# Mixture-of-experts layers on one Trainium2 core: gate and up products with the tokens stationary and 384 weight columns streaming, and their product turned on TensorE

## The chip, the cores and the metric

One core of a Trainium2 chip runs the whole program in one launch. The metric is the device time of one execution in microseconds (us), the median of several runs. "Median of 3 runs" below is from runs without the profiler; the profile is one more execution, taken by the hardware profiler.

## The reference

Four layers are chained on 4096 tokens of width 256, each with a layer norm before it and a residual around it: attention, a mixture of 64 experts, a state-space (Mamba) block, and a small mixture of 8 experts. All of it is f32. The change lies in the second layer alone:

```python
logits = x @ gate_w.T                       # 4096 x 64
topk_w, topk_ids = top_k(softmax(logits), 8)
topk_w = topk_w / (topk_w.sum(-1) + 1e-20)
g = x[rows of expert e] @ w_gate[e].T       # 256 -> 192
u = x[rows of expert e] @ w_up[e].T         # 256 -> 192
h = silu(g) * u
out = h @ w_down[e].T                       # 192 -> 256
y = sum over a token's 8 experts of topk_w * out
```

## The kernel before

The program is a row of stages, each with its own buffers and semaphores, and a barrier of all engines between two. Attention and routing come first; routing writes for each of 320 tiles of 128 slots which expert it belongs to, and for each slot the row that it takes its token from and its weight. Then comes the stage `experts` (from L1139), which the change touches, and after it `combine_scan_in`, which adds up the 8 rows of each token.

In `experts` one loop over t = 0 to 319 runs on each engine, and semaphores tie them together:

- SP (L1187 on) loads the weights of the tile's expert into slot t % 8 of a ring: w_gu, 512 KB (gate, up and the first 128 rows of down), and w_dn, 64 KB. From t = 8 on it waits until `down` of tile t - 8 is done (y_ready).
- POOL (GpSimd) has two indirect DMAs a tile. load_rows(t) (L1202) gathers 128 token rows of 1 KB into a ring of 8, after x_ready of tile t - 8. store_y(t - 10) (L1208) scatters finished rows; it stands behind load_rows(t) in the same queue and waits for y_copied of its tile.
- PE: turn(t) (L1285) transposes the gathered rows, two transposes of 128 columns, into PSUM ps_x. gate_up(t) (L1297) has the weights as the stationary operand and the tokens x_k streaming: 3 groups of 128 outputs, 2 halves of the contraction each, six matmuls of 128 columns, two passes each as f32. So gate and up come out with the features on the partitions. down(t) (L1306, L1307) multiplies h_a and h_b (stationary) with 256 columns of the down weights. The order is turn(t), gate_up(t-1), down(t-2).
- ScalarE: silu(t) in two instructions (L1232, L1233), then copy_y(t-1) (L1239), which scales a finished row by its weight.
- VectorE: copy_x(t) (L1254) moves the turned rows to SBUF; product(t-1) multiplies silu and up in two instructions (L1261, L1262) into h_a and h_b.

PSUM buffers (ps_x, ps_h, ps_y) and x_k, act, h are double: each engine may be one to two tiles away from its neighbour. The order of the work is written out by hand in these loops.

Of the kernel before, what the change touches and what calls it, by code (L numbers as in the profile page):

```python
# [21 lines left out]
ACT = mybir.ActivationFunctionType  # L22
AX_X = mybir.AxisListType.X

P = 128
T = 4096
D = 256
# [1111 lines left out]
def experts(nc, w, xn_dram, meta_dram, tile_expert, tile_row, yt_dram):  # L1139
# [3 lines left out]


    GU = 3 * P
    RING = 8
    with Stage(nc, "exp") as s:
# [5 lines left out]
        x_k = s.sb("x_k", [P, 2, KD, P])  # L1153
        act_a = s.sb("act_a", [P, 2, P])
        act_b = s.sb("act_b", [P, 2, P])
        h_a = s.sb("h_a", [P, 2, P])
        h_b = s.sb("h_b", [P, 2, P])
        y = s.sb("y", [P, RING, D])
# [4 lines left out]
        ps_x = s.ps("ps_x", [P, 2, CH])  # L1163
        ps_h = s.ps("ps_h", [P, 2, CH])
        ps_y = s.ps("ps_y", [P, 2, CH])
        te_loaded = s.sem("te_loaded")
# [4 lines left out]
        gu_ready = s.sem("gu_ready")  # L1171
        silu_ready = s.sem("silu_ready")
        h_ready = s.sem("h_ready")
        y_ready = s.sem("y_ready")
# [7 lines left out]
        with s.block() as block:  # L1182
# [42 lines left out]
            @block.scalar  # L1225
            def _(act):
                def silu(t):
                    u = t % 2
                    act.wait_ge(gu_ready, t + 1)
                    if t >= 2:  # L1230
                        act.wait_ge(h_ready, t - 1)
                    act.activation(act_a[:, u, :], ps_h[:, u, 0:P], ACT.Silu)  # L1232
                    act.activation(act_b[64:P, u, :], ps_h[0:64, u, 2 * P:3 * P], ACT.Silu).then_inc(silu_ready, 1)  # L1233

                def copy_y(t):
                    act.wait_ge(y_ready, t + 1)
                    if t >= RING:
                        act.wait_ge(y_stored[t % RING], 16 * (t // RING))
                    act.activation(y[:, t % RING, :], ps_y[:, t % 2, 0:D], ACT.Identity, scale=weight[:, t:t + 1]).then_inc(y_copied, 1)  # L1239

                act.wait_ge(ids_ready, 3)
                for t in range(SLOT_TILES):
                    silu(t)
                    if t >= 1:
                        copy_y(t - 1)
                copy_y(SLOT_TILES - 1)

            @block.vector
            def _(dve):
# [6 lines left out]
                def product(t):  # L1256
                    u = t % 2
                    dve.wait_ge(silu_ready, t + 1)
                    if t >= 2:
                        dve.wait_ge(y_ready, t - 1)  # L1260
                    dve.tensor_tensor(h_a[:, u, :], act_a[:, u, :], ps_h[:, u, P:2 * P], ALU.mult)  # L1261
                    dve.tensor_tensor(h_b[64:P, u, :], act_b[64:P, u, :], ps_h[64:P, u, 2 * P:3 * P], ALU.mult).then_inc(h_ready, 1)  # L1262

                dve.memset(h_b[0:64, :, :], 0.0).then_inc(upper_zero, 1)
                dve.memset(w_dn[0:64, :, :], 0.0).then_inc(upper_zero, 1)
# [5 lines left out]
                                  ).then_inc(ids_ready, 1)  # L1271
                copy_x(0)
                for t in range(1, SLOT_TILES):
                    copy_x(t)
                    product(t - 1)
                product(SLOT_TILES - 1)

            @block.tensor
            def _(pe):
# [8 lines left out]
                def gate_up(t):  # L1288
                    u, v = t % 2, t % RING
                    pe.wait_ge(w_loaded[v], 32 * (t // RING + 1))  # L1290
                    pe.wait_ge(x_ready, t + 1)
                    if t >= 2:
                        pe.wait_ge(h_ready, t - 1)
                    for m in range(3):
                        for k in range(KD):
                            at = k * GU + m * P
                            mm = pe.matmul(ps_h[:, u, m * P:(m + 1) * P], w_gu[:, v, at:at + P], x_k[:, u, k, :],  # L1297
                                           start=(k == 0), stop=(k == KD - 1))
                    mm.then_inc(gu_ready, 1)

                def down(t):
                    u, v = t % 2, t % RING
                    pe.wait_ge(h_ready, t + 1)
                    if t >= 2:
                        pe.wait_ge(y_copied, t - 1)
                    pe.matmul(ps_y[:, u, 0:D], h_a[:, u, :], w_gu[:, v, KD * GU:KD * GU + D], start=True, stop=False)  # L1306
                    pe.matmul(ps_y[:, u, 0:D], h_b[:, u, :], w_dn[:, v, :], start=False, stop=True).then_inc(y_ready, 1)  # L1307

                pe.wait_ge(te_loaded, 32)
                pe.wait_ge(upper_zero, 2)  # L1310
                pe.wait_ge(meta_loaded, 16 * TILE_BLOCKS)
# [5 lines left out]
                for t in range(SLOT_TILES + 2):  # L1317
                    if t < SLOT_TILES:
                        turn(t)
                    if 1 <= t <= SLOT_TILES:  # L1320
                        gate_up(t - 1)
# [1100 lines left out]
def _layout(inp):  # L2422
# [9 lines left out]

    gu = np.concatenate([gate[:, :P], up[:, :P], gate[:, P:], up[:, P:]], axis=1).transpose(0, 2, 1)
    gu = gu.reshape(EXPERTS, KD, P, 3 * P).transpose(0, 2, 1, 3).reshape(EXPERTS, P, KD * 3 * P)
# [31 lines left out]
```

## Time and profile before

| | us |
|---|---|
| median of 3 runs | 4368.28 (4365.59 to 4369.07) |
| the profiled execution, its own time | 4370.27 |
| its span in the profile | 4368.5 |
| experts' stage, first weight load issued to last store issued | 2044.5 to 2885.7 |
| PE busy over the span | 3790.6 (87%) |
| VectorE (DVE) | 2985.5 (68%) |
| ScalarE (ACT) | 2359.4 (54%) |
| GpSimd (POOL) | 2263.8 (52%) |

The stage is about a fifth of the span. Shares of the whole span say little about it. It is read by windows of time within it, by the groups of instructions of its lines, and by the timeline of single tiles. In a timeline a row merges neighbouring instructions of one line; its first number is the start of the first, its second the time to the end of the last. A matmul's row ends some 0.16 us after its last column has streamed in, so the distance from one start to the next tells how long PE was held. "PEclk" is the granted clock as a share of full speed.

### The profile page before, as it was taken

The page shows a single profiled execution, that of the slowest core. Times are in us where ns is not written, and L with a number is a line of the kernel's source. Part 1 is how long each engine was busy: PE and PEld are TensorE (multiplying, and loading weights), DVE is VectorE, ACT ScalarE, POOL GpSimd, SP SyncE. Part 2 cuts the span into 40 slices and gives each one's busy share as a digit, 9 for nine tenths or more (in the row PEclk, how much of TensorE's full clock was granted, in tenths as well). Part 3 has the DMA queues.
Part 4 walks back from the last instruction along what each step waited for, and adds up shares of the span by engine and source line. Part 5 has one row for each costly group of instructions (what it writes and reads, how often), then busy time and mean ns, then how long its engine had stood idle before and what let it go on. Part 6 is the DMA issues. An engine that isn't in the chain of part 4 may idle for free. (4 is left out here: it accounts for less than half of the span.)

```text
span 4368.5 us, 61372 instructions
## 1 busy us (share of the span) xinstructions
PE 3790.6 (87%) x19899; PEld 1921.3 (44%) x19906; DVE 2985.5 (68%) x3917; ACT 2359.4 (54%) x4824; POOL 2263.8 (52%) x2624
## 2 busy tenths in 40 slices
PE   8699999999999999962999999968677877777699
PEld 2333333333333333311988888843223333332266
DVE  4568788788878878832443333337499999999743
ACT  3477777777777777750443333326444444444243
POOL 2434544544413212305777777778377777777400
PEclk8899999999999999985999999979889989898899
DMA  5632232221222121212999999975211111111000
GB/s 181 193 95 70 74 81 54 83 70 48 57 68 58 38 72 51 52 31 84 340 332 326 326 323 324 301 251 204 68 40 41 46 45 44 44 44 44 26 29 25
DMA packets 239649, 511.41 MB, mean 117 GB/s; under 512 B 48525, under 2 KB 118051, under 8 KB 233100
## 3 DMA queue, kind: packets, MB, share of 16 engines
q1 hardware_dynamic: 195676, 422.92, 30.7%
q0 software_dynamic: 39056, 76.24, 5.8%
q10 hardware_dynamic: 4608, 8.39, 0.5%
q8 instruction: 162, 2.65, 0.3%
q14 instruction: 147, 1.20, 0.1%
HBM read 411.17 MB, written 104.60 MB: 118 GB/s over the span
## 5 line engine op out<-in xcount | busy, mean ns | idle before, releaser
L764 DVE TENSOR_REDUCE attn_part_max<-attn_score_q 128x2 f32<-128x1024 f32 (+1 forms) x1152 | 1297.7, 1161 | 306.2 <-PE attn_score_q L1007 203.7
L906 ACT ACTIVATE attn_prob<-attn_score 128x512 f32<-128x512 f32 (+3 forms) x2304 | 1158.2, 565 | 392.2 <-PE attn_score L1045 388.0
L1045 PE MATMUL attn_score<-attn_q_rows,attn_k_rows 99*128 99x512 bf16 (+3 forms) x2304 | 744.8, 364 | 4.1 <-ACT attn_prob L906 4.1
L1924 POOL TENSOR_TENSOR mb_gain<-mb_dtx,mb_b_row 128x2048 f32<-128x2048 f32 x128 | 579.0, 4526 | 248.8 <-DVE mb_h L1970 219.4
L1970 DVE TENSOR_TENSOR_SCAN mb_h<-mb_decay,mb_last,mb_gain 128x512 f32<-128x512 f32 x512 | 615.3, 1264 | 56.3 <-POOL mb_gain L1924 34.4
L1063 PE MATMUL attn_acc<-attn_prob,attn_v_all 128*32 128x512 f32 (+3 forms) x4608 | 624.2, 569 | 6.7 <-DVE attn_part_max L764 4.1
L1854 ACT ACTIVATE mb_decay<-mb_dt,mb_a_col 128x512 f32<-128x512 f32 x512 | 351.8, 687 | 483.0 <-DVE mb_h L1970 482.8
L1782 PE MATMUL mb_ps_y<-mb_ch,mb_ident 128*128 128x512 f32 x1024 | 544.4, 682 | 3.9 <-DVE mb_ch L1978 3.9
L1007 PE MATMUL attn_score_q<-attn_k_rows,attn_q_rows 96*128 96x512 bf16 x1792 | 534.6, 379 | 10.6 <-DVE attn_v_all L755 6.2
L1045 PEld LDWEIGHTS attn_score<-attn_q_rows,attn_k_rows 99*128 99x128 bf16 x2304 | 216.1, 96 | 649.9 <-ACT attn_prob L906 415.6
L1297 PE MATMUL exp_ps_h<-exp_x_k,exp_w_gu 128*128 128x128 f32 x3840 | 483.5, 276 | 0.0
L1297 PEld LDWEIGHTS exp_ps_h<-exp_x_k,exp_w_gu 128*128 128x128 f32 x3840 | 456.6, 193 | 0.1
L1261 DVE TENSOR_TENSOR exp_h_a<-exp_act_a,exp_ps_h 128x128 f32<-128x128 f32 x320 | 92.2, 288 | 453.4 <-ACT exp_act_b L1233 450.6
L659 POOL TENSOR_SCALAR_AFFINE_SELECT attn_prob<-attn_prob 128x128 f32<-128x128 f32 x512 | 131.5, 294 | 500.8 <-ACT attn_prob L906 500.4
L1208 POOL DMA_INDIRECT y_rows<-exp_y,exp_to_row x320 | 325.5, 1017 | 99.5 <-issue 71.8
L1202 POOL DMA_INDIRECT exp_rows<-x_rows,exp_from_row x320 | 309.7, 968 | 105.5 <-issue 87.6
L1782 PEld LDWEIGHTS mb_ps_y<-mb_ch,mb_ident 128*128 128x128 f32 x1024 | 227.7, 222 | 255.2 <-issue 246.1
L1978 DVE TENSOR_TENSOR mb_ch<-mb_h,mb_ps_c 128x2048 f32<-128x2048 f32 x128 | 292.8, 2287 | 11.4 <-issue 0.4
L1232 ACT ACTIVATE exp_act_a<-exp_ps_h 128x128 f32<-128x128 f32 x320 | 88.8, 278 | 389.7 <-PE exp_ps_h L1297 388.6
L730 POOL DMA_INDIRECT slot_meta<-attn_meta,attn_slot x256 | 250.9, 980 | 67.5 <-issue 54.9
L1774 PE MATMUL mb_ps_c<-mb_c_part,mb_sel 96*128 96x512 bf16 x128 | 54.5, 425 | 248.4 <-DVE mb_ch L1978 246.5
L1007 PEld LDWEIGHTS attn_score_q<-attn_k_rows,attn_q_rows 96*128 96x128 bf16 x1792 | 172.8, 98 | 163.9 <-DVE attn_part_max L764 12.0
(274 smaller groups left out, 4924.5 us busy)
## 6 DMA issues: line engine op xcount, KB each, us to landing
exp_w_gu<-in_gate_up SPq DMA_DIRECT2D x320, 512.0 KB
csin_got<-y_rows SPq DMA_DIRECT2D x32, 1024.0 KB
mb_b_row<-b_rows SPq DMA_DIRECT2D x128, 256.0 KB
exp_w_dn<-in_down SPq DMA_DIRECT2D x320, 64.0 KB
num_rows<-attn_acc_sb SPq DMA_DIRECT2D x128, 128.0 KB
attn_half<-num_rows SPq DMA_DIRECT2D x32, 512.0 KB, 4.7
qk_rows<-qkv_part SPq DMA_DIRECT2D x32, 384.0 KB
attn_q_rows<-qk_rows SPq DMA_DIRECT2D x128, 96.0 KB
```

Of the source, the lines that this page charges most:

```text
L764: dve.tensor_reduce(part_max[:, p % PART_RING, 2 * a:2 * a + 2, q:q + 1], score_q[:, item % 2, :, 0:width], AX_X, ALU.max).then_inc(max_ta ...
L906: act.activation(prob[:, s % 2, r, lo:CH], score[:, item % 3, lo:CH], ACT.Exp, scale=DH ** -0.5).then_inc(score_taken, 1)
L1007: mm = pe.matmul(out, lhs, k_rows[0:ROWS, k0:k0 + CH], start=True, stop=True)
L1045: pe.matmul(score[:, item % 3, lo:CH], k_rows[0:ROWS + 3, k0:k0 + P], q_rows[0:ROWS + 3, p % Q_RING, lo:CH], start=True, stop=True).then_i ...
L1063: mm = pe.matmul(acc[32 * r:32 * r + 32, lo:CH], v_all[:, 4 * q + r, c:c + 32], prob[:, s % 2, r, lo:CH], start=(q == 0 and j > 0), stop=( ...
L1202: pool.indirect_dma_start(out=rows[:, t % RING, :], out_offset=None, in_=xn_dram, in_offset=bass.IndirectOffsetOnAxis(from_row[:, t:t + 1], 0)
L1208: pool.indirect_dma_start(out=yt_dram, out_offset=bass.IndirectOffsetOnAxis(to_row[:, t:t + 1], 0), in_=y[:, t % RING, :], in_offset=None, ...
L1297: mm = pe.matmul(ps_h[:, u, m * P:(m + 1) * P], w_gu[:, v, at:at + P], x_k[:, u, k, :], start=(k == 0), stop=(k == KD - 1))
L1782: mm = pe.matmul(ps_y[:, m, :], ident[:], ch[:, g % 2, m, :], start=(n == 0), stop=(n == NS - 1))
L1854: act.activation(decay[:, i % 2, :], dt[:, c % 2, m, :], ACT.Exp, scale=a_col[:, m, n:n + 1]).then_inc(decay_ready, 1)
L1924: pool.tensor_tensor(gain[:, g % 2], dtx[:, c % 2], b_row[:, g % RING, :].unsqueeze(1).to_broadcast([P, KI, CH]), ALU.mult).then_inc(gain_ ...
L1970: dve.tensor_tensor_scan(h[:, m, :], decay[:, i % 2, :], gain[:, g % 2, m, :], last[:, n, m:m + 1], ALU.mult, ALU.add).then_inc(h_ready, 1)
```

## The change

The tokens x_k become the stationary operand of gate and up, and the weights stream: two matmuls of 384 columns (192 gate, 192 up) for the six of 128. Gate and up now come out with tokens on the partitions, so their product hid has to be turned before down can contract over the features: two transposes (turn_hid) into a new PSUM buffer ps_t, and a copy to SBUF (copy_h). Silu and the product become one instruction each. The second transpose takes columns 64 to 191, so that its upper 64 rows meet the zeroed half of w_dn, and the memset of h_b goes. ScalarE's copy_y runs one tile later in its loop, and the columns of the weights are laid out as [gate, up].

```diff
+        silu = s.sb("silu", [P, 2, FF])
+        hid = s.sb("hid", [P, 2, FF])
+        h_k = s.sb("h_k", [P, 2, 2, P])
...
+        ps_t = s.ps("ps_t", [P, 2, CH])
...
@@ scalar
-                    act.activation(act_a[:, u, :], ps_h[:, u, 0:P], ACT.Silu)
-                    act.activation(act_b[64:P, u, :], ps_h[0:64, u, 2 * P:3 * P], ACT.Silu).then_inc(silu_ready, 1)
+                        act.wait_ge(hid_ready, t - 1)
+                    act.activation(silu[:, u, :], ps_h[:, u, 0:FF], ACT.Silu).then_inc(silu_ready, 1)
...
-                    silu(t)
-                    if t >= 1:
-                        copy_y(t - 1)
+                    make_silu(t)
+                    if t >= 2:
+                        copy_y(t - 2)
+                copy_y(SLOT_TILES - 2)
                 copy_y(SLOT_TILES - 1)
@@ vector
+                        dve.wait_ge(hid_turned, t - 1)
+                    dve.tensor_tensor(hid[:, u, :], silu[:, u, :], ps_h[:, u, FF:2 * FF], ALU.mult).then_inc(hid_ready, 1)
+
+                def copy_h(t):
+                    u = t % 2
+                    dve.wait_ge(hid_turned, t + 1)
+                    if t >= 2:
                         dve.wait_ge(y_ready, t - 1)
-                    dve.tensor_tensor(h_a[:, u, :], act_a[:, u, :], ps_h[:, u, P:2 * P], ALU.mult)
-                    dve.tensor_tensor(h_b[64:P, u, :], act_b[64:P, u, :], ps_h[64:P, u, 2 * P:3 * P], ALU.mult).then_inc(h_ready, 1)
+                    dve.tensor_copy(h_k[:, u].rearrange("p a n -> p (a n)"), ps_t[:, u, 0:2 * P]).then_inc(h_ready, 1)
...
-                copy_x(0)
-                for t in range(1, SLOT_TILES):
-                    copy_x(t)
-                    product(t - 1)
-                product(SLOT_TILES - 1)
+                for t in range(SLOT_TILES + 2):
+                    if t < SLOT_TILES:
+                        copy_x(t)
+                    if t >= 2:
+                        copy_h(t - 2)
+                    if 1 <= t <= SLOT_TILES:
+                        product(t - 1)
@@ tensor
                     if t >= 2:
+                        pe.wait_ge(hid_ready, t - 1)
+                    for k in range(KD):
+                        mm = pe.matmul(ps_h[:, u, 0:GU], x_k[:, u, k, :], w_gu[:, v, k * GU:(k + 1) * GU], start=(k == 0),
+                                       stop=(k == KD - 1))
+                    mm.then_inc(gu_ready, 1)
+
+                def turn_hid(t):
+                    u = t % 2
+                    pe.wait_ge(hid_ready, t + 1)
+                    if t >= 2:
                         pe.wait_ge(h_ready, t - 1)
-                    for m in range(3):
-                        for k in range(KD):
-                            at = k * GU + m * P
-                            mm = pe.matmul(ps_h[:, u, m * P:(m + 1) * P], w_gu[:, v, at:at + P], x_k[:, u, k, :],
-                                           start=(k == 0), stop=(k == KD - 1))
-                    mm.then_inc(gu_ready, 1)
+                    for a in range(2):
+                        mm = pe.transpose(ps_t[:, u, a * P:(a + 1) * P], hid[:, u, a * 64:a * 64 + P], ident[:])
+                    mm.then_inc(hid_turned, 1)
...
-                    pe.matmul(ps_y[:, u, 0:D], h_a[:, u, :], w_gu[:, v, KD * GU:KD * GU + D], start=True, stop=False)
-                    pe.matmul(ps_y[:, u, 0:D], h_b[:, u, :], w_dn[:, v, :], start=False, stop=True).then_inc(y_ready, 1)
+                    pe.matmul(ps_y[:, u, 0:D], h_k[:, u, 0, :], w_gu[:, v, KD * GU:KD * GU + D], start=True, stop=False)
+                    pe.matmul(ps_y[:, u, 0:D], h_k[:, u, 1, :], w_dn[:, v, :], start=False, stop=True).then_inc(y_ready, 1)
...
                 for t in range(SLOT_TILES + 2):
                     if t < SLOT_TILES:
                         turn(t)
+                    if t >= 2:
+                        turn_hid(t - 2)
                     if 1 <= t <= SLOT_TILES:
                         gate_up(t - 1)
                     if t >= 2:
                         down(t - 2)
```

PE's order before, from the first turn of the stage (exp_ps_x is the turned rows, exp_ps_h gate and up, exp_ps_y the result of down):

```order
L1285 MATMUL exp_ps_x<-exp_ident,exp_rows 128x128 x4
L1297 MATMUL exp_ps_h<-exp_x_k,exp_w_gu 128x128 x6
L1285 MATMUL exp_ps_x<-exp_ident,exp_rows 128x128 x2
L1297 MATMUL exp_ps_h<-exp_x_k,exp_w_gu 128x128 x6
L1306 MATMUL exp_ps_y<-exp_w_gu,exp_h_a 128x256
L1307 MATMUL exp_ps_y<-exp_w_dn,exp_h_b 128x256
```

PE's order in the changed kernel, from the same place (exp_ps_t is the turned product):

```order
L1296 MATMUL exp_ps_x<-exp_ident,exp_rows 128x128 x4
L1306 MATMUL exp_ps_h<-exp_w_gu,exp_x_k 128x384 x2
L1296 MATMUL exp_ps_x<-exp_ident,exp_rows 128x128 x2
L1316 MATMUL exp_ps_t<-exp_ident,exp_hid 128x128 x2
L1306 MATMUL exp_ps_h<-exp_w_gu,exp_x_k 128x384 x2
L1324 MATMUL exp_ps_y<-exp_w_gu,exp_h_k 128x256
L1325 MATMUL exp_ps_y<-exp_w_dn,exp_h_k 128x256
```

The turn of tile t - 2's product stands between the turn of tile t's rows and gate_up of tile t - 1. From the end of a tile's gate_up to the turn of its product lie one down and one turn of rows.

ScalarE's order in the changed kernel, at the start of the stage:

```order
L1236 ACT_TABLE_LOAD
L1236 ACTIVATE exp_silu<-exp_ps_h 128x192
L1236 ACTIVATE exp_silu<-exp_ps_h 128x192
L1236 ACTIVATE exp_silu<-exp_ps_h 128x192
L1242 ACTIVATE exp_y<-exp_ps_y,exp_weight 128x256
L1236 ACTIVATE exp_silu<-exp_ps_h 128x192
```

The first copy of a result comes behind the third silu; before, it came behind the second.

## Rows read from the trace of the kernel before

**Rows 1.** Busy time by windows of 100 us in the experts' stage, all engines.
```profile
core 0: us, PE busy (x) PEld busy (x) DVE busy (x) ACT busy (x) POOL busy (x), PEclk, DMA share, GB/s
2060.00:2160.00 100.00, 100.00 (x729) 94.07 (x728) 40.60 (x121) 41.65 (x120) 75.07 (x76) 0.97 0.97 328
...
2460.00:2560.00 100.00, 96.34 (x698) 86.56 (x698) 38.62 (x116) 39.28 (x117) 76.50 (x77) 1.00 0.97 326
2760.00:2860.00 100.00, 93.73 (x674) 83.31 (x673) 37.67 (x113) 38.31 (x114) 76.43 (x77) 1.00 1.00 290
```

**Rows 2.** Groups by line, experts' stage: count, busy us, mean ns, idle before.
```profile
L1208 POOL DMA_INDIRECT y_rows<-exp_y,exp_to_row x320 | 325.5, 1017 | 99.5 <-issue 71.8 <-ACT exp_y L1239 27.7
L1202 POOL DMA_INDIRECT exp_rows<-x_rows,exp_from_row x320 | 309.7, 968 | 105.5 <-issue 87.6 <-DVE exp_x_k L1254 7.9 <-DVE exp_from_row L1270 6.7
...
L1285 PE MATMUL exp_ps_x<-exp_ident,exp_rows 128*128 128x128 f32 x640 | 128.1, 282 | 35.5 <-DMA exp_rows<-x_rows,exp_from_row 32.9 <-DVE exp_h_b L1262 1.5
```

**Rows 3.** Timeline of POOL, loads of tiles 16 and 32: start, duration, instruction.
```profile
2082.35 0.97 POOL L1202 DMA_INDIRECT exp_rows<-x_rows,exp_from_row  x1 [0.30 <-DVE exp_x_k L1254]
...
2123.90 0.97 POOL L1202 DMA_INDIRECT exp_rows<-x_rows,exp_from_row  x1 [0.30 <-issue]
```

**Rows 4.** Timeline of one steady tile, all engines.
```profile
2404.95 0.38 PE L1285 MATMUL exp_ps_x<-exp_ident,exp_rows 128*128 128x128 f32 x2
...
2405.17 1.50 PE L1297 MATMUL exp_ps_h<-exp_x_k,exp_w_gu 128*128 128x128 f32 x12
...
2405.50 0.42 DVE L1254 COPY exp_x_k<-exp_ps_x 128x256 f32<-128x256 f32 x1
...
2406.51 0.60 PE L1306 MATMUL exp_ps_y<-exp_w_gu,exp_h_a 128*128 128x256 f32 x2
2406.71 0.28 ACT L1232 ACTIVATE exp_act_a<-exp_ps_h 128x128 f32<-128x128 f32 x1 [1.08 <-PE exp_ps_h L1297]
...
2407.00 0.27 ACT L1233 ACTIVATE exp_act_b<-exp_ps_h 64x128 f32<-64x128 f32 x1
...
2407.30 0.29 DVE L1261 TENSOR_TENSOR exp_h_a<-exp_act_a,exp_ps_h 128x128 f32<-128x128 f32 x1 [1.38 <-issue]
2407.38 0.38 PE L1285 MATMUL exp_ps_x<-exp_ident,exp_rows 128*128 128x128 f32 x2
```

**Rows 5.** Timeline of the stage's first tiles.
```profile
2063.02 1.28 ACT L1232 ACT_TABLE_LOAD   x1 [85.12 <-PE exp_ps_h L1297]
2063.16 2.66 PE L1297 MATMUL exp_ps_h<-exp_x_k,exp_w_gu 128*128 128x128 f32 x12
...
2065.21 0.29 DVE L1262 TENSOR_TENSOR exp_h_b<-exp_act_b,exp_ps_h 64x128 f32<-64x128 f32 x1
...
2065.56 0.30 PEld L1306 LDWEIGHTS exp_ps_y<-exp_w_gu,exp_h_a 128*128 128x128 f32 x2
...
2066.53 0.38 PE L1285 MATMUL exp_ps_x<-exp_ident,exp_rows 128*128 128x128 f32 x2
```

**Rows 6.** Timeline of PE, turn of tile 16.
```profile
2098.04 0.38 PE L1285 MATMUL exp_ps_x<-exp_ident,exp_rows 128*128 128x128 f32 x2
```

**Rows 7.** Timeline of the last tile: its load, turn, copy and store.
```profile
2869.14 0.97 POOL L1202 DMA_INDIRECT exp_rows<-x_rows,exp_from_row  x1 [0.30 <-issue]
...
2877.07 0.38 PE L1285 MATMUL exp_ps_x<-exp_ident,exp_rows 128*128 128x128 f32 x2
...
2883.44 0.47 ACT L1239 ACTIVATE exp_y<-exp_ps_y,exp_weight 128x256 f32<-128x256 f32 x1 [1.07 <-PE exp_ps_y L1307]
2884.68 0.98 POOL L1208 DMA_INDIRECT y_rows<-exp_y,exp_to_row  x1 [0.56 <-issue]
```

**Rows 8.** Timeline of PE in the last stage, four f32 passes of 512 columns.
```profile
4203.02 1.88 PE L2152 MATMUL small_ps_v<-small_w_v,x_t 128*128 128x512 f32 x4
4204.73 0.59 PE L2168 MATMUL small_ps_o<-small_w_o,small_hid 128*128 128x256 f32 x2
```

**Rows 9.** Groups by line and shape, two of other stages.
```profile
L906 ACT ACTIVATE attn_prob<-attn_score 128x256 f32<-128x256 f32 x128 | 49.3, 385 | 0.0
...
L1558 DVE TENSOR_TENSOR x_t<-x_t,csin_ps_t 128x256 f32<-128x256 f32 x32 | 12.3, 419 | 44.3 <-PE csin_ps_t L1424 44.3
```

More of the change, by code:

```diff
@@ L1153, in experts @@
         x_k = s.sb("x_k", [P, 2, KD, P])
[L1154 to L1157, printed above, removed]
+        silu = s.sb("silu", [P, 2, FF])
+        hid = s.sb("hid", [P, 2, FF])
+        h_k = s.sb("h_k", [P, 2, 2, P])
         y = s.sb("y", [P, RING, D])
@@ L1172, in experts @@
         silu_ready = s.sem("silu_ready")
+        hid_ready = s.sem("hid_ready")
+        hid_turned = s.sem("hid_turned")
         h_ready = s.sem("h_ready")
@@ L1226, in _, with make_silu @@
             def _(act):
-                def silu(t):
+                def make_silu(t):
                     u = t % 2
@@ L1230, in silu @@
                     if t >= 2:
-                        act.wait_ge(h_ready, t - 1)
-                    act.activation(act_a[:, u, :], ps_h[:, u, 0:P], ACT.Silu)
-                    act.activation(act_b[64:P, u, :], ps_h[0:64, u, 2 * P:3 * P], ACT.Silu).then_inc(silu_ready, 1)
+                        act.wait_ge(hid_ready, t - 1)
+                    act.activation(silu[:, u, :], ps_h[:, u, 0:FF], ACT.Silu).then_inc(silu_ready, 1)
                 def copy_y(t):
@@ L1259, in product @@
                     if t >= 2:
+                        dve.wait_ge(hid_turned, t - 1)
[4 more added lines that the diff above has]
+                    if t >= 2:
                         dve.wait_ge(y_ready, t - 1)
-                    dve.tensor_tensor(h_a[:, u, :], act_a[:, u, :], ps_h[:, u, P:2 * P], ALU.mult)
-                    dve.tensor_tensor(h_b[64:P, u, :], act_b[64:P, u, :], ps_h[64:P, u, 2 * P:3 * P], ALU.mult).then_inc(h_ready, 1)
-                dve.memset(h_b[0:64, :, :], 0.0).then_inc(upper_zero, 1)
+                    dve.tensor_copy(h_k[:, u].rearrange("p a n -> p (a n)"), ps_t[:, u, 0:2 * P]).then_inc(h_ready, 1)
                 dve.memset(w_dn[0:64, :, :], 0.0).then_inc(upper_zero, 1)
@@ L1305, in down @@
                         pe.wait_ge(y_copied, t - 1)
-                    pe.matmul(ps_y[:, u, 0:D], h_a[:, u, :], w_gu[:, v, KD * GU:KD * GU + D], start=True, stop=False)
-                    pe.matmul(ps_y[:, u, 0:D], h_b[:, u, :], w_dn[:, v, :], start=False, stop=True).then_inc(y_ready, 1)
+                    pe.matmul(ps_y[:, u, 0:D], h_k[:, u, 0, :], w_gu[:, v, KD * GU:KD * GU + D], start=True, stop=False)
+                    pe.matmul(ps_y[:, u, 0:D], h_k[:, u, 1, :], w_dn[:, v, :], start=False, stop=True).then_inc(y_ready, 1)
                 pe.wait_ge(te_loaded, 32)
-                pe.wait_ge(upper_zero, 2)
+                pe.wait_ge(upper_zero, 1)
                 pe.wait_ge(meta_loaded, 16 * TILE_BLOCKS)
@@ L2431, in _layout @@
     gate, up, dn = (f(f"L0_ffn_w_{n}") for n in ("gate", "up", "down"))
-    gu = np.concatenate([gate[:, :P], up[:, :P], gate[:, P:], up[:, P:]], axis=1).transpose(0, 2, 1)
+    gu = np.concatenate([gate, up], axis=1).transpose(0, 2, 1)
     gu = gu.reshape(EXPERTS, KD, P, 3 * P).transpose(0, 2, 1, 3).reshape(EXPERTS, P, KD * 3 * P)
```

## The prediction

> **What bounds the kernel now.** The change touches one stage, the experts'. I read the stage by windows first, then its groups of instructions, then the timeline of one tile, then its first and last microseconds. The windows show three resources near full [rows 1]: PE 100, 96 and 94% busy at a granted clock of 0.97 to 1.00, POOL 75 to 77%, DMA 97 to 100%. Busy shares alone do not say which one sets the pace.
>
> POOL does. Its two indirect DMA instructions per tile last 968 and 1017 ns [rows 2], and about 0.30 us lies before each, put down to "issue": it waits for nothing. 16 loads after 2082.35 us comes the load at 2123.90 [rows 3], 2.597 us a tile. The two durations and two gaps make 2.59. POOL's total is 635 us of work and 205 us of gaps [rows 2], 640 instructions x 0.30 = 192 of them unavoidable, so it really waited for some 13 us, mostly before its first load and for the last tiles. The stage is as long as POOL's row of instructions.
>
> PE is faster than that, by little. In one tile [rows 4] the two turns of the rows start at 2404.95, the 12 gate and up passes at 2405.17, the four down passes at 2406.51, the next turns at 2407.38: 0.22 + 1.34 + 0.87 us. When PE has everything, 13 tiles take from 2066.53 [rows 5] to 2098.04 [rows 6] (turns of tiles 3 and 16): 2.424 us a tile. At tile 16 PE is 15.7 us behind POOL (load 2082.35 [rows 3]). By gaining 0.17 us a tile it closes that, and then waits for gathered rows: 32.9 us on the matmuls of the turns [rows 2]; at the last tile it is only 7.9 us behind (load 2869.14, matmul 2877.07 [rows 7]). This catching up is why PE's slow start costs the stage nothing today.
>
> **The change part by part.**
>
> *Gate and up.* Now 12 passes of 128 columns (6 matmuls of f32, two passes each), 1.34 us, 0.112 each. After: 4 passes of 384 columns. No such f32 pass stands in the trace with its spacing clean, but its neighbours do: 256 columns take 0.217 (four from 2406.51 to 2407.38 [rows 4]), 512 columns 0.4275 (four from 4203.02 to 4204.73 [rows 8]). Passes go by columns, so 384 are 0.322 and four 1.29 us. Saved: 0.05 us a tile. The bounds are 4 x 0.217 = 0.87 and 4 x 0.4275 = 1.71; I take the middle, since 384 lies midway and 128, 256 and 512 stand in proportion.
>
> The Trainium skill ("TensorE: Matmul & The Clock Gate", section Back-to-back issue gap) speaks of a sustained spacing of about 81 ns at 128 columns and 131 ns at 512, set by weight loads as much as by columns. By it 12 narrow passes would be dear and 4 wide ones cheap, and PE would gain several tenths of a microsecond a tile. This trace does not agree: 112 and 428 ns, a ratio of 3.8 for four times the columns.
>
> *Turning the product.* Two transposes of 128 columns more, one pass each as those of the rows: +0.22 us a tile. PE's cycle becomes 2.424 - 0.05 + 0.22 = 2.594 us. That is POOL's 2.597 within what I can read, so PE can no longer catch up.
>
> *The new wait.* PE's order is turn(t), turn_hid(t-2), gate_up(t-1), down(t-2). Call E the moment when the last gate and up pass of a tile has streamed (2406.51 in rows 4). ScalarE starts 0.20 later; silu of 128x192 in one instruction is 0.33 (278 ns at 128 columns [rows 4], plus 64 columns at 0.84 ns, since 256 take 385 [rows 9]); 0.03 to VectorE (2407.27 to 2407.30); the product over 192 columns is 0.35 (288 ns at 128 [rows 4], 419 at 256 [rows 9]); 0.06 to the weight load (2065.50 to 2065.56 [rows 5]). Together the product is ready at E + 0.98. Between lie two down matmuls (0.87) and the turns of another tile (0.22), and the weight load of turn_hid wants to start one pass ahead: E + 0.98 too. No slack, no stall; I price it at zero, with up to 0.1 us a tile above, since both ends of this are read to 0.01 to 0.03 and nothing covers an error. Below zero it cannot go. Queued behind this wait on PE are gate_up and down, thus everything.
>
> *Other work that moves.* VectorE: one product of 0.35 for two of 0.29, and one copy of 128x256 more (0.425 us, as the copy of x_k at 2405.50 [rows 4]): 1.2 us a tile of 2.6. copy_h stands behind copy_x and ends some 1.1 us after the turns, while down needs it 1.4 to 1.7 us after them: hidden by gate_up, with 0.3 us left. ScalarE: 0.33 for 0.55 us. copy_y(t) now stands behind silu(t+2), so a row of results is stored some 3.6 us later. POOL's stores wait longer and its queued loads with them, but a load then still comes some 16 us ahead of its turn, where 5 to 8 us suffice [rows 7]. Weight slots are still freed by down in the same place of the loop, so SP's transfers keep their 8 tiles of lead, and their bytes are the same. The memset that goes lay beside the barrier's wait: nothing.
>
> *The start.* silu(0) comes after a table load: 2063.02 + 1.28 + 0.33 + 0.03 + 0.35 + 0.06, so turn_hid(0) can start at 2065.1. Before, PE streamed gate_up(1) meanwhile (12 passes from 2063.16, 2.5 us [rows 5]); now it idles and does that after. The rest, two turns, gate_up(1) and down(0), ends at 2067.5 at full clock and at 2069.0 if the clock stays at half for gate_up(1) (2.5 us at half, 1.29 at full). Turn 3 stood at 2066.53: +1.0 to +2.5, and I take +2.4, since PE's idle time lies just ahead of where the clock rose.
>
> *The end.* From the turns of the last tile to the end of its copy_y were 6.84 us (2877.07 to 2883.91 [rows 7]). After, with two exposed turns of the product and a copy: 1.73 + 1.03 + 1.51 + 1.03 + 0.22 + 0.20 + 0.43 + 0.12 + 0.87 + 0.21 + 0.47 = 7.8: +1.0.
>
> **The sum.** From turn 3 to turn 319 were 2877.07 - 2066.53 = 810.5 us; now 316 x 2.594 = 819.7: +9.2. With +2.4 and +1.0 it is +12.6 us. POOL has its own path: its first store waits for the later y(0), some 4.5 us, and it would issue the last load at 2873.6, 15 us ahead of PE's turn at 2888.7. It no longer sets the end. The profiled execution took 4370.27 us (span 4368.5); it becomes 4382.9. It stood 2.0 us above the median of its runs, 4368.28, so the median becomes **4380.9 us**, +0.29%. Anything within 0.2% (8.7 us) of no change counts as the same, about what a measurement of this kernel can tell.
>
> **The rivals.**
> 1. *The product comes late.* If the chain above is longer than its cover by 0.03 to 0.15 us, each tile pays that: +9 to +47 us, at 0.06 us +19, which is 4400. For it speaks the missing slack, against it that every link was read from the same engines and shapes. Chance 0.20.
> 2. *POOL keeps the pace.* If PE's cycle is at most 2.56 us, PE still wins back its start (8 us over 316 tiles is 0.027 each), and the stage ends with POOL: 0 to +7 us, 4368 to 4375. It needs a few hundredths that the sum does not see, or a start that costs nothing. Chance 0.14.
> 3. *Weight loads, not columns, pace PE.* They fall from 18 to 12 a tile; PEld is 83 to 94% busy [rows 1]. In proportion PE's cycle would be 2.424 x 12/18 = 1.6 us, POOL would set the pace from the first tile on, and the lag at the end would shrink from 7.9 to some 5: -3 us, 4365, the same. The Trainium skill's spacing (the same section) amounts to this. Against it stands the proportion of spacing to columns. Chance 0.08.
> 4. *Faster.* Both must hold: PE below 2.53 us, and POOL's instructions shorter. At the end, with less beside them, a store took 0.98 us where 1.02 is usual [rows 2, 7]. With 0.04 us off each of the two the pace would be 2.52, and 304 tiles save 23 us: 4345. It decides only once PE's cycle is below POOL's. Chance 0.03.
>
> **How the numbers follow.** The forecast has 0.55. Most of it lies above +8.7 us (its own range is +7 to +17, from the start's 1.5 us, and 0.005 us a tile either way). With all of rival 1 that makes slower 0.70; rivals 2 and 3 and the rest of the forecast make same 0.27; rival 4 is faster 0.03. The range goes from 4369, which leaves out rivals 3 and 4 and the lowest of 2, to 4402, which takes in the first through 0.07 us a tile.
>
> **What the profile after would show.** Right: passes of 384 columns start 0.32 us apart; turn_hid follows the turns with no idle time put down to VectorE; PE at 99 to 100% in every window to the end; no waits for gathered rows; POOL waiting for copy_y; some 15 us from the last load to its turn. Wrong: idle time before the weight loads of turn_hid in most tiles (rival 1); POOL at 2.597 with PE waiting for rows at the end (rivals 2 and 3); POOL's instructions shorter than 968 and 1017 ns (rival 4).

## The result, and the profile after

The changed kernel takes 4383.66 us in the median of 6 runs (4378.68 to 4383.97), the kernel before in the same comparison 4366.41 us. The ratio is 1.0037, with a 95% interval of 1.0024 to 1.0050: slower by 0.37%, some 16 us. The profiled execution of the changed kernel took 4378.68 us, with a span of 4377.0; it was the quickest of its six, while the profiled one of before was slower than all six of its own. The two spans differ by 8.5 us only, while the experts' stage alone grew by 19.6: the stages around it, whose code is the same, took 11 us less in this trace. So stretches of the experts' stage are compared here, not spans, and a few us of any time can come from elsewhere.

From the first transfer of the stage to the first of the next one, the stage took 2041.40 to 2892.21 before and 2038.34 to 2908.72 after: 850.8 and 870.4 us, +19.6.

Busy time by windows in the changed kernel (us, then busy us and count of PE, PEld, DVE, ACT, POOL, granted clock, DMA share, GB/s):

```profile
2060.00:2160.00 100.00, 98.28 (x444) 71.65 (x443) 41.14 (x112) 26.70 (x75) 71.16 (x73) 0.97 0.90 301
...
2460.00:2560.00 100.00, 100.00 (x466) 73.80 (x466) 42.64 (x116) 27.14 (x78) 76.51 (x78) 1.00 0.97 324
...
2760.00:2860.00 100.00, 95.18 (x435) 69.07 (x434) 40.25 (x109) 25.06 (x72) 73.72 (x75) 1.00 0.96 282
```

Against [rows 1], PE is now full in the middle window where it had 96%, with fewer instructions. PEld is down from 87 to 74. POOL stands at 76.5 in both: the middle of the stage runs as fast as before. In the last window PE has idle time, as before; it is looked at below.

One steady tile of the changed kernel, the timeline of all engines (start, duration, instruction):

```profile
2460.70 0.35 DVE L1265 TENSOR_TENSOR exp_hid<-exp_silu,exp_ps_h 128x192 f32<-128x192 f32 x1 [1.12 <-ACT exp_silu L1236]
...
2461.00 0.38 PE L1296 MATMUL exp_ps_x<-exp_ident,exp_rows 128*128 128x128 f32 x2
2461.11 0.25 PEld L1316 LDWEIGHTS exp_ps_t<-exp_ident,exp_hid 128*128 128x128 f32 x2
2461.21 0.38 PE L1316 MATMUL exp_ps_t<-exp_ident,exp_hid 128*128 128x128 f32 x2
...
2461.43 1.46 PE L1306 MATMUL exp_ps_h<-exp_w_gu,exp_x_k 128*128 128x384 f32 x4
2461.76 0.42 DVE L1272 COPY exp_h_k<-exp_ps_t 128x256 f32<-128x256 f32 x1
...
2462.72 0.59 PE L1324 MATMUL exp_ps_y<-exp_w_gu,exp_h_k 128*128 128x256 f32 x2
2462.93 0.33 ACT L1236 ACTIVATE exp_silu<-exp_ps_h 128x192 f32<-128x192 f32 x1 [1.90 <-PE exp_ps_h L1306]
...
2463.29 0.36 DVE L1265 TENSOR_TENSOR exp_hid<-exp_silu,exp_ps_h 128x192 f32<-128x192 f32 x1 [1.12 <-ACT exp_silu L1236]
...
2463.59 0.38 PE L1296 MATMUL exp_ps_x<-exp_ident,exp_rows 128*128 128x128 f32 x2
```

Read it against [rows 4]: the tile takes 2461.00 to 2463.59, 2.59 us for 2.43; turning the product 0.22 (2461.21 to 2461.43), gate and up 1.29 (2461.43 to 2462.72) for 1.34. The product that turn_hid turns here ends at 2461.05 (2460.70 + 0.35); the weight load of turn_hid starts at 2461.11, 0.05 to 0.06 behind it. It comes at the last moment, and no matmul waits.

The groups of the stage in the changed kernel, by line (busy us, mean ns, idle before and what ended it):

```profile
L1306 PE MATMUL exp_ps_h<-exp_w_gu,exp_x_k 128*128 128x384 f32 x1280 | 469.1, 489 | 4.8 <-DMA exp_w_dn<-in_down 4.8
L1212 POOL DMA_INDIRECT y_rows<-exp_y,exp_to_row x320 | 325.2, 1016 | 119.5 <-issue 97.0 <-ACT exp_y L1242 22.5
...
L1296 PE MATMUL exp_ps_x<-exp_ident,exp_rows 128*128 128x128 f32 x640 | 123.0, 274 | 8.6 <-DMA exp_rows<-x_rows,exp_from_row 8.6
L1316 PE MATMUL exp_ps_t<-exp_ident,exp_hid 128*128 128x128 f32 x640 | 122.6, 273 | 1.7 <-DVE exp_hid L1265 1.7
```

The matmuls of the turns waited 32.9 us for gathered rows before [rows 2]; now 8.6, all of it at the start of the stage. POOL hardly waits either: only 22.5 us before its stores are put down to ScalarE's copies, where it was 27.7 before [rows 2], and its loads come 2.595 us apart. The two engines run level, PE with a lag that it can no longer work off. New is a wait for weights. It makes the idle time of the last window and is read off shorter windows and the timeline of PE around it:

```profile
2800.00:2820.00 20.00, 20.00 (x95) 14.84 (x94) 8.89 (x24) 5.52 (x16) 15.11 (x17) 1.00 0.97 273
2820.00:2840.00 20.00, 17.65 (x79) 12.48 (x78) 6.91 (x19) 4.78 (x14) 15.42 (x16) 1.00 1.00 256
```

```profile
2831.19 1.56 PE L1306 MATMUL exp_ps_h<-exp_w_gu,exp_x_k 128*128 128x384 f32 x4 [1.46 <-DMA exp_w_dn<-in_down]
...
2845.53 1.56 PE L1306 MATMUL exp_ps_h<-exp_w_gu,exp_x_k 128*128 128x384 f32 x4 [1.34 <-DMA exp_w_dn<-in_down]
```

PE waits for the weights of six tiles, 296 to 301, so the turns of tiles 298 to 303 come late, by 6.4 us together; meanwhile the DMA engines are 100% busy at 256 GB/s. In the middle of the stage they moved 324.

The start and the end, timelines of the changed kernel:

```profile
2060.64 1.28 ACT L1236 ACT_TABLE_LOAD   x1 [85.74 <-PE exp_ps_h L1306]
...
2062.70 0.69 PE L1316 MATMUL exp_ps_t<-exp_ident,exp_hid 128*128 128x128 f32 x2 [1.73 <-DVE exp_hid L1265]
...
2063.18 2.77 PE L1306 MATMUL exp_ps_h<-exp_w_gu,exp_x_k 128*128 128x384 f32 x4
...
2066.94 0.38 PE L1296 MATMUL exp_ps_x<-exp_ident,exp_rows 128*128 128x128 f32 x2
```

```profile
2876.60 0.97 POOL L1206 DMA_INDIRECT exp_rows<-x_rows,exp_from_row  x1 [0.30 <-issue]
...
2892.57 0.38 PE L1296 MATMUL exp_ps_x<-exp_ident,exp_rows 128*128 128x128 f32 x2
...
2899.93 0.47 ACT L1242 ACTIVATE exp_y<-exp_ps_y,exp_weight 128x256 f32<-128x256 f32 x1 [1.55 <-PE exp_ps_y L1325]
...
2901.18 0.98 POOL L1212 DMA_INDIRECT y_rows<-exp_y,exp_to_row  x1 [0.40 <-issue]
```

PE idles for the first product, as foreseen. The last load is 16.0 us ahead of its turn (2876.60 to 2892.57), where it was 7.9 [rows 7]: PE never caught up.

### The profile page after: what moved, and what is told of

Same layout as the page of the kernel before. It is cut to its first block and busy times, and to the rows that moved or that the text cites. A ratio compares the mean times of both kernels' runs of the same rounds, so it can differ in the third digit from the quotient of the medians.

```text
span 4377.0 us, 57847 instructions
## 1 busy us (share of the span) xinstructions
PE 3815.0 (87%) x17979; PEld 1806.9 (41%) x17986; DVE 3019.9 (69%) x3916; ACT 2255.9 (52%) x4504; POOL 2261.3 (52%) x2624
## 3 DMA queue, kind: packets, MB, share of 16 engines
q8 instruction: 148, 2.42, 0.2%
## 5 line engine op out<-in xcount | busy, mean ns | idle before, releaser
L1306 PE MATMUL exp_ps_h<-exp_w_gu,exp_x_k 128*128 128x384 f32 x1280 | 469.1, 489 | 4.8 <-DMA exp_w_dn<-in_down 4.8
L1236 ACT ACTIVATE exp_silu<-exp_ps_h 128x192 f32<-128x192 f32 x320 | 106.0, 331 | 613.8 <-PE exp_ps_h L1306 604.4
L1212 POOL DMA_INDIRECT y_rows<-exp_y,exp_to_row x320 | 325.2, 1016 | 119.5 <-issue 97.0
L1265 DVE TENSOR_TENSOR exp_hid<-exp_silu,exp_ps_h 128x192 f32<-128x192 f32 x320 | 113.5, 355 | 368.1 <-ACT exp_silu L1236 367.0
L1306 PEld LDWEIGHTS exp_ps_h<-exp_w_gu,exp_x_k 128*128 128x128 f32 x1280 | 219.3, 191 | 91.6 <-DMA exp_w_dn<-in_down 6.2
```

The costliest lines, as they stand in the source:

```text
L1212: pool.indirect_dma_start(out=yt_dram, out_offset=bass.IndirectOffsetOnAxis(to_row[:, t:t + 1], 0), in_=y[:, t % RING, :], in_offset=None, ...
L1306: mm = pe.matmul(ps_h[:, u, 0:GU], x_k[:, u, k, :], w_gu[:, v, k * GU:(k + 1) * GU], start=(k == 0), stop=(k == KD - 1))
```

## The experiments

Names that begin with b_ edit the kernel before, with a_ the changed kernel. For each, besides the ratio to the kernel before, its trace gives three numbers: PE's cycle (the median distance between the turns of two tiles), the time from the turn of tile 3 to that of tile 319, and the stage's whole length. Each has one trace. The kernel before was timed along with each group of runs (medians 4363.4 to 4373.4 us), and each ratio is to the one timed with it. "The lag" below is the time from a tile's load on POOL to its turn on PE.

| | PE's cycle | tile 3 to 319 | stage | ratio to before (95%) |
|---|---|---|---|---|
| before | 2.425 | 810.5 | 850.8 | 1 |
| changed | 2.593 | 825.6 | 870.4 | 1.0037 (1.0024 to 1.0050) |
| b_plus | 2.533 | 818.3 | 858.7 | 1.0010 (1.0000 to 1.0020) |
| a_plus | 2.702 | 858.3 | 900.6 | 1.0102 (1.0085 to 1.0118) |
| b_plain | 2.425 | 803.1 | 841.6 | 0.9939 (0.9920 to 0.9958) |
| a_plain | 2.592 | 819.8 | 863.3 | 1.0011 (1.0001 to 1.0021) |
| b_plain_halfw | 2.424 | 766.0 | 804.3 | 0.9874 (0.9859 to 0.9889) |
| a_oneturn | 2.484 | 822.1 | 865.9 | 1.0029 (1.0019 to 1.0039) |
| a_silu384 | 2.700 | 856.4 | 901.2 | 1.0113 (1.0096 to 1.0130) |
| a_hidfirst | 2.758 | 871.6 | 915.5 | 1.0145 (1.0128 to 1.0162) |
| a_copyearly | 2.593 | 827.0 | 871.5 | 1.0046 (1.0030 to 1.0063) |
| a_spread | 2.592 | 819.2 | 862.8 | 1.0026 (1.0016 to 1.0035) |
| b_spread | 2.425 | 806.8 | 851.2 | 0.9986 (0.9977 to 0.9995) |
| a_oneturn_spread | 2.484 | 808.9 | 853.8 | 1.0019 (1.0010 to 1.0028) |

**The same work added to both kernels.** One transpose more per tile, of rows that are there, into columns of ps_x that nobody reads:

```diff
+                    pe.transpose(ps_x[:, t % 2, 3 * P:4 * P], rows[:, t % RING, 0:P], ident[:])
```

b_plus. Expected:

> The kernel before with one transpose of 128 columns more per tile on PE (0.109 us), whose result nobody reads. Theory (PE's cycle against POOL's): PE's cycle rises from 2.424 to 2.533 us and stays below POOL's 2.597, so PE still catches up and POOL sets the end: 0 to +3 us against before. Rival (any work added on PE costs, since PE is 94 to 100% busy): 320 x 0.109 = +35 us.

a_plus. Expected:

> The changed kernel with the same unread transpose of 128 columns per tile. Theory: PE sets the pace now, its cycle rises from 2.593 to 2.702: +35 us against the changed kernel, +52 against before. Rival (POOL keeps the pace and the later copies of y make it wait): 0 to +5 us against the changed kernel, until PE's cycle is clearly above POOL's 2.597, thus at most +35 minus nothing; the pair with b_plus tells: the same edit costs nothing there and all of itself here.

PE's cycle rose by 0.108 us in both. In the kernel before that cost 0.10% (4 us), in the changed one 1.0102 against 1.0037, 0.65% or 28 us; from tile 3 to 319 it is +7.8 against +32.7. So the edit costs little below POOL's pace and almost all of itself above it. In b_plus the 4 us (0 to 9) and the 7.8 are more than the 0 to 3 expected, but no 316 x 0.108 = 34: up to tile 290 its PE catches up as before (the lag falls from 17.1 us at tile 16 to 6.9), then tiles 293 and 296 and, above all, 305 to 310 come late, and it ends at 16.2.

**POOL relieved in both.** The gather is left out; SP loads 128 consecutive rows for each tile, the same bytes:

```diff
-                    pool.indirect_dma_start(out=rows[:, t % RING, :], out_offset=None, in_=xn_dram,
-                                            in_offset=bass.IndirectOffsetOnAxis(from_row[:, t:t + 1], 0)
-                                            ).then_inc(rows_loaded[t % RING], 16)
...
+                    if t >= RING:
+                        sp.wait_ge(x_ready, t - RING + 1)
+                    r0 = t % (T // P) * P
+                    sp.dma_start(rows[:, v, :], xn_dram[r0:r0 + P, :]).then_inc(rows_loaded[v], 16)
```

b_plain. Expected:

> The kernel before with the gather left out: SP loads 128 consecutive token rows for each tile by a plain DMA of the same bytes, so POOL has only the stores (wrong tokens enter, the work is the same in size). Theory: POOL's cycle falls to about 1.3 us and PE's 2.424 sets the pace from the first tile: the last turn comes at 2066.5 + 316 x 2.424 = 2832.5 instead of 2877.1: -40 to -45 us against before. Rival (the DMA engines at 0.97 set the pace): the bytes are the same, 0 to -10 us.

a_plain. Expected:

> The changed kernel with the gather replaced in the same way. Theory: PE's 2.593 sets the pace with or without POOL's loads: -7 to +2 us against the changed kernel (the 6 us that PE waited for weights near tile 300 may go). Rival (POOL still sets the pace there): -20 us or more.

b_plain gave 0.61% (23 us between the medians, 4350.0 and 4372.8), some half of what I expected, and its stage shows less still: 9.2 us, of them 7.4 from tile 3 to 319. Where the other 14 us or more of its time lie, outside the stage, stays open; what follows rests on the stage. The windows of b_plain say why it gained so little:

```profile
2160.00:2260.00 100.00, 98.40 (x723) 90.65 (x722) 40.15 (x120) 40.94 (x121) 39.78 (x41) 1.00 0.99 333
2460.00:2560.00 100.00, 97.06 (x704) 87.23 (x703) 39.14 (x117) 39.72 (x117) 38.31 (x40) 1.00 0.99 331
```

POOL is down to 38 of 100 us, so it no longer bounds; yet PE waits for rows, with the DMA engines 99% busy. Right behind POOL stands the next limit: 316 tiles in 803.1 us are 2.54 us a tile, and from tile 100 to 200, where PE's head start is used up, it is 2.57, against 2.60 in the kernel before. a_plain took 11 us less than the changed kernel (0.26%), more than the 7 expected; its stage is 7.1 us shorter. Tile 3 to 319 is 5.8 us shorter, as no tile comes late near 300, and the first tiles start earlier, since plain rows need no slot numbers first (turn 3 is 22.7 us after the stage's start for 28.6). Against that, the next stage starts 11.1 us after the last store for 6.6, in all three kernels with plain rows; no run shows why. PE's cycle is 2.592 and 2.593. So POOL bounds the kernel before, and not the changed one.

b_plain_halfw takes the weights of every second tile once only, besides the plain rows:

```diff
+                    if t >= RING and v % 2:
+                        continue
                     sp.dma_start(w_gu[:, v, :], ...
...
-                    pe.wait_ge(w_loaded[v], 32 * (t // RING + 1))
+                    pe.wait_ge(w_loaded[v], 32 * (t // RING + 1 if v % 2 == 0 else 1))
```

> The kernel before with plain loads of consecutive rows for the gather, and with the weights of every second tile loaded only once (30% fewer bytes, wrong weights). With plain rows alone the stage was 9 us shorter, not 44, and PE waited for rows at a DMA share of 0.99. Theory (the DMA engines, at 2.54 us a tile, stand just under POOL's 2.597): without that limit PE's 2.424 sets the pace: 316 tiles take 766 us (803 with plain rows alone), -37 us against that run, about -55 to -60 against before. Rival (something else, as HBM latency of the row loads, holds PE at 2.54): 0 to -5 us against the run with plain rows.

766.0 us from tile 3 to 319, as worked out, and 1.26% (55 us) less than before. Its window shows a full PE and DMA engines with room:

```profile
2460.00:2560.00 100.00, 100.00 (x744) 93.71 (x743) 41.18 (x123) 42.23 (x125) 40.93 (x42) 1.00 0.73 229
```

So three limits stand close together in the kernel before: POOL at 2.60 us a tile, the DMA engines at 2.57, PE at 2.42.

**A part of the change undone.** a_oneturn turns only the first half of the product from tile 2 on (the second half of h stays stale, features 128 to 191; the expectation calls them the lower ones):

```diff
-                    for a in range(2):
+                    for a in range(2 if t < 2 else 1):
```

> The changed kernel with one of the two transposes of the product left out from tile 2 on (the lower features of h stay stale). Theory (PE's cycle against POOL's): PE's cycle falls from 2.593 to 2.484 us, below POOL's 2.597, so PE catches up again and POOL sets the end: within -2 to +6 us of before, -12 to -17 against the changed kernel, and not the -35 us that 320 x 0.109 would give. Rival (the later copies of results and the longer chain, not PE's work, cost the time): no change against the changed kernel.

It came to 1.0029, about 3 us less than the changed kernel: a miss. PE's cycle fell to 2.484, and until tile 290 all went as expected: the lag behind POOL's loads fell from 19.4 us at tile 8 to 14.6, 9.0, 5.6 and 7.6 at tiles 16, 64, 160 and 290. Then it rose to 17.8 at tile 310. PE's windows of a_oneturn there:

```profile
2820.00:2840.00 20.00, 17.99 (x78) 12.23 (x77) 8.53 (x23) 4.87 (x14) 15.13 (x17) 1.00 0.94 241
2840.00:2860.00 20.00, 16.39 (x56) 10.96 (x57) 4.82 (x14) 3.48 (x10) 13.73 (x14) 0.83 0.84 220
```

and from its timeline of PE:

```profile
2841.03 2.93 PE L1306 MATMUL exp_ps_h<-exp_w_gu,exp_x_k 128*128 128x384 f32 x4 [2.25 <-DMA exp_w_dn<-in_down]
2843.75 0.79 PE L1324 MATMUL exp_ps_y<-exp_w_gu,exp_h_k 128*128 128x256 f32 x2
```

The DMA rate falls to 241 and 220 GB/s, PE waits for weights and rows, and the granted clock is 0.83 in the second window, so waiting costs once more: behind 2.25 us of idle time the four passes of gate and up took 2.72 us (2841.03 to 2843.75) where 1.29 is usual. This is the late stretch of the changed kernel and of b_plus, near the same tiles.

**The chain made longer, and its cover shorter.** a_silu384 takes silu over all 384 columns:

```diff
-                    act.activation(silu[:, u, :], ps_h[:, u, 0:FF], ACT.Silu).then_inc(silu_ready, 1)
+                    act.activation(silu[:, u, :], ps_h[:, u, 0:2 * FF], ACT.Silu).then_inc(silu_ready, 1)
...
-                    dve.tensor_tensor(hid[:, u, :], silu[:, u, :], ps_h[:, u, FF:2 * FF], ALU.mult).then_inc(hid_ready, 1)
+                    dve.tensor_tensor(hid[:, u, :], silu[:, u, 0:FF], ps_h[:, u, FF:2 * FF], ALU.mult).then_inc(hid_ready, 1)
```

> The changed kernel with silu taken over all 384 columns (the upper half is not used): ScalarE's instruction grows from 0.33 to about 0.49 us. In the changed kernel's trace the weight load of turn_hid starts 0.05 us after the product ends, so it comes at the last moment, while its matmul has 0.05 us to spare. Theory: 0.16 - 0.05 = 0.11 us a tile, +35 us against the changed kernel. Rival (the chain is covered by down and turn with room to spare, ScalarE is 27% busy): 0.

a_hidfirst has turn_hid(t - 2) ahead of turn(t), and copy_h ahead of copy_x:

> The changed kernel with turn_hid(t-2) ahead of turn(t) on PE, and copy_h ahead of copy_x on VectorE. The same instructions, but the chain from gate_up to turn_hid is covered by 0.87 us of down instead of 1.08. Theory: 0.22 - 0.05 = 0.17 us a tile, +50 to +55 us. Rival: 0, if the queue ahead of PE hides the wait.

PE's cycle came as worked out in both: 2.700 (+0.107) and 2.758 (+0.165). Against the changed kernel the times are up 0.76% (33 us) and 1.08% (47 us). The second is just under the 50 to 55 expected: from tile 3 to 319 it is +46.0, since at 2.76 us a tile no tile comes late near 300 and the 6 us of the changed kernel are not paid. In the timeline of a_silu384 the wait is seen:

```profile
2461.13 0.35 DVE L1265 TENSOR_TENSOR exp_hid<-exp_silu,exp_ps_h 128x192 f32<-128x192 f32 x1 [1.38 <-ACT exp_silu L1236]
2461.27 0.38 PE L1296 MATMUL exp_ps_x<-exp_ident,exp_rows 128*128 128x128 f32 x2
2461.54 0.20 PEld L1316 LDWEIGHTS exp_ps_t<-exp_ident,exp_hid 128*128 128x128 f32 x2
2461.55 0.44 PE L1316 MATMUL exp_ps_t<-exp_ident,exp_hid 128*128 128x128 f32 x2
...
2461.82 1.46 PE L1306 MATMUL exp_ps_h<-exp_w_gu,exp_x_k 128*128 128x384 f32 x4
```

The product ends at 2461.48, the weight load follows at 2461.54, and from the turns of the rows to gate_up are 0.55 us where the changed kernel has 0.43. ScalarE is busy a quarter of the time in the changed kernel, and 0.16 us more of it cost 0.107 per tile: 0.05 us went uncharged. They do not lie ahead of the weight load, which follows the product by the same time in both kernels (in the median of 320 tiles 0.056 us, and 0.054 in a_silu384), but behind it: the matmul starts 0.1 us behind the load in the changed kernel and 0.01 here.

a_copyearly has copy_y(t - 1) behind silu(t), as before:

> The changed kernel with ScalarE's copy_y(t-1) behind silu(t), as in the kernel before. It undoes the only part that delays POOL's stores. Theory: PE sets the pace and POOL has some 10 us to spare, so -2 to +2 us against the changed kernel; the copy of tile t-1 now stands in front of silu(t+1) and ends long before it. Rival (POOL, held back by late copies, makes the stage longer): -4 to -10 us.

1.0046, with an interval that overlaps the changed kernel's, and a stage 1.1 us longer: no gain. With both intervals a gain of some 5 us is the most that could be hidden there, so the rival's 4 to 10 us are out but for their lower edge. The later stores cost nothing that can be seen.

**The late tiles near 300.** The last tiles hold padding only, and every padding slot gathered the same row, 4096. The edit gives partition p row 4096 - 32 p for such a slot (own_row holds 32 p); such a slot's result is not stored, so nothing else changes:

```diff
+                pool.iota(own_row[:], [[0, TILE_BLOCKS * P]], base=0, channel_multiplier=32).then_inc(own_ready, 1)
...
+                dve.tensor_scalar(pad[:], to_row[:], TOPK.bit_length() - 1 + 12, None, ALU.arith_shift_right
+                                  ).then_inc(pad_ready, 1)
...
+                dve.tensor_tensor(pad[:], pad[:], own_row[:], ALU.mult).then_inc(pad_ready, 1)
...
+                dve.tensor_tensor(from_row[:], from_row[:], pad[:], ALU.subtract).then_inc(ids_ready, 1)
```

a_spread. Expected:

> The changed kernel with the padding slots' rows spread: where a slot holds no token, all of them gathered the same row 4096; now partition p gathers row 4096 - 32 p (the result of such a slot is not stored). Theory (from tile 290 on nearly all gathers read one row, the DMA engines are 100% busy at 256 GB/s, and PE, which has no slack left, waits 6 us for weights there): those waits go and the DMA rate stays above 300 GB/s: -5 to -8 us against the changed kernel, with 1 us given back for four more instructions ahead of the first load. Rival (the late weights have another cause, as the ring's depth): 0 to +2 us.

b_spread. Expected:

> The kernel before with the same spread rows. Theory: POOL sets the pace, and only the lag at the end is shorter, 5.5 us for 7.9: -1 to -4 us against before, +1 us for the extra instructions. Rival (the DMA engines, not POOL, set the pace in the whole stage): -10 us or more, since partly filled tiles hold padding slots everywhere.

a_oneturn_spread has this and the single turn. Expected:

> The changed kernel with one transpose of the product left out and the padding rows spread. With one transpose left out alone, PE's lag behind POOL fell from 19 to 7.6 us by tile 290, as the theory says, but then single tiles around 302 came 4 us late and the lag ended at 14 us, so only 3 us of the forecast 12 to 17 came. Theory (the gathers of one padding row delay the weights there): with spread rows the lag at the last tile is 5 to 7 us, turn 3 to turn 319 take 808 to 813 us (822 before the spread, 810 in the kernel before), and the time is 0 to +4 us from before. Rival (the late tiles come from something else in PE's or ScalarE's order): still 820 us or more and +10 us.

In a_spread no tile is late: tile 3 to 319 take 819.2 us, against 819.7 in the prediction's sum and 825.6 in the changed kernel. From 2460 to 2560 us the two traces move the same, 325 and 324 GB/s. Its windows where the changed kernel had 273 and 256 GB/s:

```profile
2800.00:2820.00 20.00, 20.00 (x92) 14.62 (x91) 8.51 (x24) 5.43 (x16) 15.24 (x16) 1.00 0.96 321
2820.00:2840.00 20.00, 20.00 (x95) 14.62 (x94) 8.69 (x24) 5.00 (x15) 15.30 (x16) 1.00 0.90 287
```

The DMA view of the window from 2820 to 2840 us tells whose packets changed. q1 carries the weights, q0 POOL's gathers and stores; the columns are packets, MB and the share of the 16 engines' time. First the changed kernel:

```profile
q1 hardware_dynamic: 1549, 4.08, 61.4%
q0 software_dynamic: 746, 1.03, 38.2%
```

then a_spread:

```profile
q1 hardware_dynamic: 1791, 4.73, 75.4%
q0 software_dynamic: 751, 1.00, 14.4%
```

The 1.0 MB of q0 are gathers alone (7.7 tiles of 131 KB). Those of one row take 38.2% of the engines' time, those of spread rows 14.4% for the same bytes. A packet of weights takes no longer beside them (15% of the time for each MB, and 16%); less time is left for the weights.

The ratios of a_spread and the changed kernel differ by 0.11% (5 us), the lower end of the forecast, though their intervals overlap, and in one window the rate is 287 GB/s and not above 300; the trace is the better witness. The other traces with one padding row, of b_plus, a_plus, a_oneturn, a_silu384 and a_copyearly, have late tiles between 293 and 310 too, at the pace of each; a_hidfirst, the slowest, has none, and in the three with spread rows the lag stays as it was. In a_oneturn_spread the lag at the last tile is 4.8 us, and tile 3 to 319 take 808.9, inside the 808 to 813 expected: with PE's cycle under POOL's and nothing late, POOL sets the end again. Its stage is 3.0 us longer than before's, but its ratio says +8 us (4 to 12), more than its stage shows; where the rest lies stays open. b_spread is the one version that leaves nothing out and is quicker than both kernels, by 0.14% (0.05 to 0.23%) against before. Its stage does not show this: the stretch from tile 3 to 319 is 3.7 us shorter, but turn 3 came 2.1 us later, and the last store ends 2.0 us later behind the last turn. With a lag of 4.6 us at the end POOL's own row of stores ends the stage, 15.2 us behind its last load, so what PE gains there is not gained by the stage.

## Why the prediction was right

The forecast was +12.6 us, 4380.9; measured were 4383.66, +17 between the medians and +16 by the ratio. That the two times lie only 2.8 us apart is part luck: the kernel before came out 1.9 us below the median that the sum started from, and in the profiled stage the three terms of the sum are +18.5 together (2.4, 15.1 and 1.0; the other 1.1 of its 19.6 lie ahead of the first turn). Point by point:

- **POOL bounds the kernel before.** Shown by the pair b_plain and a_plain and by b_plus. What I had missed is the second limit right behind it: I read the DMA share of 0.97 and asked only whether POOL explained the pace. b_plain showed the DMA engines at 2.57 us a tile. It did not matter for the forecast's pace, but of the 40 to 45 us that I expected from relieving POOL only 23 came, and 9 in the stage.
- **Passes go by columns.** 384 columns took 0.322 us, by the 1.29 us of four. The Trainium skill's sustained spacing ("TensorE: Matmul & The Clock Gate", Back-to-back issue gap) does not describe these f32 passes: 12 narrow ones against 4 wide ones differed by 0.05 us a tile, although they have 8 weight loads fewer.
- **PE's cycle** was put at 2.594 and is 2.593. POOL's is 2.595 in the changed kernel, so "PE can no longer catch up" holds by the thinnest margin: 0.003 us a tile for a lag of 13 to 16 us.
- **The new wait** was priced at zero with no slack. Its links add up to 0.97 us, not 0.98; the trace has 0.98 (2462.72 to the load one tile on, 2463.70). The weight load comes 0.05 us behind the product, no matmul waits, and a_silu384 and a_hidfirst cost all but 0.05 us of what they add, +0.107 and +0.165.
- **The start** was put at +2.4 us. From the matmul of the stage's first turn to that of tile 3 were 8.87 us before (2057.66 to 2066.53) and are 11.22 now (2055.72 to 2066.94): +2.35. As the sum had it, gate_up(1) ran at half clock (2063.18 to 2065.74). But that it agrees to 0.1 is partly luck: in the traces of the changed kernel's variants this stretch takes from 8.7 us (a_plus) to 11.8.
- **The end** was put at 7.8 us from the last turn to the end of its copy, and is 7.8 (2892.57 to 2900.40, where the copy that starts at 2899.93 ends).
- **From turn 3 to turn 319** the sum had 819.7 us; it was 825.6. This is the term that was mis-sized: +15.1 us instead of +9.2. The missing 6 are the six tiles that came late near tile 300, for want of weights. I had written that weight slots keep their 8 tiles of lead and that the bytes are the same, and left that stretch at the rate of the others, although the last window of [rows 1] shows 290 GB/s at a share of 1.00. In the kernel before, PE had slack to make up for it. a_spread, without the slow gathers, gives 819.2. By this the sign "PE at 99 to 100% in every window to the end" failed in the last one (95%).
- **POOL's own path** was said to be 15 us ahead of PE: the last load was 16.0 us ahead of its turn, and a_copyearly gained nothing. The sign "POOL waiting for copy_y" did not come, though: 22.5 us, less than before. POOL runs at its own pace, which is level with PE's.

Of the rivals, a late product (1) did not happen, but lies 0.05 us away; POOL keeping the pace (2) was nearer than it looks, since one transpose less, with spread rows, brings it back (its 8 us over 316 tiles are 0.025 each, not 0.027); the weight loads (3) are refuted by the 0.322 us; shorter POOL instructions (4) did not come: 967 and 1016 ns, as before.

## What to carry to other kernels

Read the pace of a stage as a race of engines with their own time per tile, and write all of them down, DMA included. An engine a few per cent below the slowest is not free: its margin pays for its late start and for every stretch in which something is late, and a change that uses up the margin costs those, not its own work (here 0.17 us a tile of PE, 53 us in all, cost 16). And where a new dependence has a chain of engines as long as the work that covers it, price the next edit on any engine of the chain, however idle: of 0.16 and 0.22 us more a tile, all but 0.05 was paid.

## What the runs showed of the hardware that was not expected

Gathers whose indices all name one 1 KB row hold the DMA engines longer for the same bytes: 38.2% of their time against 14.4% with spread rows, in the window from 2820 to 2840 us. The packets of the weights are not slower themselves, but get less of the engines: 273 and 256 GB/s in all against 321 and 287 in the same two windows, and weights issued six tiles (15.7 us) ahead came up to 1.7 us late. When PE waited there longer, the granted clock fell too (0.83 in one window of 20 us of a_oneturn, behind idle stretches of 2.25 and 2.06 us), and single tiles of that run took 4 us longer than their 2.5.
